# Routing chunks 4 and 5 as two groups instead of one

**Profiler page.** How to read it: one execution, slowest core, us unless ns; L and a number is a source line. 1 busy time by engine, 2 the same in 40 slices (tenths; PEclk the granted TensorE clock), 3 DMA queues, 4 the chain that set the end, 5 groups by cost and what they waited for, 6 DMA issues and landing times.

```text
span 638.2 us, 18074 instructions
## 1 busy us (share of the span) xinstructions
PE 569.3 (89%) x6773; PEld 436.3 (68%) x6871; DVE 491.9 (77%) x1133; ACT 430.6 (67%) x745; POOL 202.5 (32%) x186
## 2 busy tenths in 40 slices
PE   2565899999999997999999999999999998888884
PEld 1354577777777775777777777777777786765553
DVE  6999577787697875768787878787878877676587
ACT  2576798677777764777777677777776775655573
POOL 4787000020020383001102774202027743505440
PEclk9879799999999998999999999999999998999998
DMA  9700666884454444454544655544445512223431
GB/s 255 281 1 2 198 193 208 286 251 140 161 206 163 150 173 175 150 166 150 166 162 146 210 192 179 182 150 167 162 146 204 195 40 80 79 68 92 112 85 51
DMA packets 64645, 98.60 MB, mean 154 GB/s; under 512 B 4120, under 2 KB 45872, under 8 KB 64560
## 3 DMA queue, kind: packets, MB, share of 16 engines
q1 hardware_dynamic: 58592, 87.83, 41.3%
q0 software_dynamic: 3584, 7.35, 3.9%
q10 hardware_dynamic: 2384, 2.26, 1.3%
HBM read 80.63 MB, written 16.78 MB: 153 GB/s over the span
## 4 chain that ended last, share of the span: by engine, by line
PE 67%; issue 10%; DVE 10%; DVEq 5%; ACT 4%; POOL 4%; DMA 1%; ACTq 0%
PE ps_s L746 9%; PE ps_o L802 8%; PE ps_o L806 8%; PE ps_o L804 8%; PE ps_s L741 7%; PE ps_s L744 7%; PE ps_s L745 4%; POOL xs_rows L533 3%; PE ps_y L852 2%; PE ps_y L847 2%; PE ps_z L835 2%; PE ps_y L853 1%; PE ps_t L817 1%; PE ps_y L854 1%; DVE base L1335 1%
## 5 line engine op out<-in xcount | busy, mean ns | idle before, releaser
L620 ACT ACTIVATE e_f<-ps_s 128x512 f32<-128x512 f32 x256 | 152.4, 597 | 102.9 <-PE ps_s L746 100.7
L1115 DVE TENSOR_TENSOR e_l<-e_f,e_h 128x1024 bf16<-128x1024 f32 x128 | 159.5, 1246 | 76.8 <-ACT e_h L622 72.5
L806 PE MATMUL ps_o<-xa,e_l 128*128 128x129 f16 x1024 | 182.6, 222 | 0.0
L802 PE MATMUL ps_o<-xa,e_h 128*128 128x129 f16 x1024 | 182.4, 222 | 0.0
L804 PE MATMUL ps_o<-xl,e_h 128*128 128x128 bf16 x1024 | 182.2, 220 | 0.0
L622 ACT ACTIVATE e_h<-e_f 128x1024 f16<-128x1024 f32 x128 | 135.3, 1057 | 4.0
L802 PEld LDWEIGHTS ps_o<-xa,e_h 128*128 128x128 f16 x1024 | 100.6, 98 | 8.3 <-issue 2.5
L804 PEld LDWEIGHTS ps_o<-xl,e_h 128*128 128x128 f16 x1024 | 101.1, 99 | 5.9
L741 PE MATMUL ps_s<-mask_i,noedge 128*128 128x128 bf16 x1024 | 100.0, 221 | 3.1 <-ACT kqh L596 2.4
L533 POOL DMA_INDIRECT xs_rows<-w_in,idx x56 | 66.1, 1180 | 115.7 <-issue 115.7
L746 PE MATMUL ps_s<-kqh,kql 128*128 128x512 f16 x256 | 97.8, 382 | 5.1 <-issue 0.2
(11 more groups left out here) (211 smaller groups left out, 1035.4 us busy)
## 6 DMA issues: line engine op xcount, KB each, us to landing
adj_in<-in_adj_dram SPq DMA_DIRECT2D x32, 2048.0 KB, 8.9
xs_rows<-xs SPq DMA_DIRECT2D x18, 256.0 KB, 9.0
xs<-xs_rows SPq DMA_DIRECT2D x18, 256.0 KB, 3.0
ys_rows<-w_in SPq DMA_DIRECT2D x18, 256.0 KB, 2.5
base<-in_x_dram SPq DMA_DIRECT2D x4, 512.0 KB, 7.0
out_dram<-base SPq DMA_DIRECT2D x8, 256.0 KB, 2.6
w_in<-in_L_ffn_W_dram ACTq DMA_DIRECT2D x1, 1024.0 KB, 9.3
xs_rows<-w_in,idx POOLq DMA_INDIRECT x56
```

Source lines behind the costliest of these rows:

```text
L620: A.activation(e_f[:, n % 2, b * CH:(b + 1) * CH], ps_s[:, v % 3, :], ACT.Exp, scale=SC).then_inc(e_ok, 1)
L802: M.matmul(ps_o[:, s, 0:D + 1], e_h[:, u, w], tile(xa, j), start=False, stop=False, skip_group_check=True)
L806: mm = M.matmul(ps_o[:, s, 0:D + 1], e_l[:, u, w], tile(xa, j), start=False, stop=True, skip_group_check=True)
L1115: V.tensor_tensor(e_l[:, u], e_f[:, n % 2], e_h[:, u], ALU.subtract).then_inc(el_ok, 1)
```

**Starting point.**

- time, median of 3 runs: 642.45 us (640.76 to 642.71)
- the profiled execution: 639.96 us, its span 638.2 us
- PE (TensorE) busy: 569.3 us, 89%
- DVE (VectorE) busy: 491.9 us, 77%
- ACT (ScalarE) busy: 430.6 us, 67%
- POOL (GpSimd) busy: 202.5 us, 32%
- PE's share of the chain that ended last: 67%

**Task.**

```python
def layer(x, adj, ...):
    x = x + gnn(layernorm(x), adj, Wq, Wk)
    x = x + ffn(layernorm(x), Wg, bg, bias, W1, b1, W2, b2)

def gnn(f, adj, Wq, Wk):
    Qn, Kn = cos_normalize(f @ Wq.T), cos_normalize(f @ Wk.T)
    att = softmax(where(adj > 0, Kn @ Qn.T, NEG), axis=1)
    m = (sum(adj, 1) > 0)[:, None]
    return 0.5 * (m * (att @ f) + (1 - m) * f) + 0.5 * f

def ffn(x, ...):                          # 8 experts, hidden width 256
    v, i = top_k(x @ Wg + bg + bias, 2)
    combine = scatter of softmax(v) at i  # (rows, 8)
    y = relu(x @ W1[e] + b1[e]) @ W2[e] + b2[e]     for every e
    return sum over e of combine[:, e] * y[e]
```

**Modification.** The groups that are routed together are a tuple of chunk numbers. All tables that hang on it (tiles per group, first tile, steps, pieces) are computed from it as the kernel is built.

```diff
-    GROUPS = ((0, 1), (2, 3), (4, 5), (6,))
+    GROUPS = ((0, 1), (2, 3), (4,), (5,), (6,))
```

**Predicted.** TensorE was taken to bound the main loop, with the tail behind it wholly on the path to the end. Kernel before 642.45 + 24.0 (tail) - 5.5 (main loop) + 1.5 (routing) = 662.5 us, range 655 to 668.

**Outcome.** The kernel now needs 4.5% more time.

The kernel became slower: 668.87 us as the median of 4 runs (667.99 to 670.38), against 641.61 us for the kernel before in the same series (639.73 to 642.71). The ratio on record is 1.0446, 95% interval 1.042 to 1.0472 (the two medians by themselves give 1.0425). The profiled execution has a span of 667.1 us against 638.2.

What follows compares the result with a forecast made beforehand.

Steps and rivals of the forecast that it cites:

- The main cause: Tail behind the main loop: 33 tiles in place of 20, ending 13 steps later, all on the path to the end.
- The saving in the main loop: Main loop: 58 tiles in place of 64, at 1.0 us a tile or a bit less; six fewer save 5.5 us.
- one more routing: Chunk 5: one more count and routing, put at 1.5 us, like a 1.26 us TensorE stand at another hand-over.
- The dense part: After the tail: the dense part and its mixes keep order and length, still hiding the last group's gathers.
- Thirteen steps add 24.0 us: Tail: 13 further steps at 1.85 us, taken from 1.92 and 1.82 us per step in the kernel before.
- nothing else of weight: Tail: premise that it does one tile per step and no other work that matters; its end releases the dense chunk.
- the rate at which further tail steps would just pay for the tiles saved: Tail: strongest not-slower case, extra tiles overlapping down to 0.4 us, time about 642 us; chance of same 0.02.

**Why the time came out above the prediction.**

Forecast were 662.5 us with a range of 655 to 668; measured were 668.9. The direction held and the loss was under-sized: 20 us forecast, 27.3 measured.

**The main cause, as forecast.** The tail is the part behind the main loop: one expert tile per step and no attention work to share the step with. It went from 20 to 33 steps. Splitting chunks 4 and 5 made 30 tiles of 23, and chunk 4's tiles ran one per step in chunk 7 where the old group ran two, so six tiles left the main loop too; of the 13 new tail steps seven are for added tiles and six for moved ones. The tail went from 42.0 to 76.0 us, +34.0, and nothing else grew by over 1 us. Two runs show that it is the steps in the tail that cost, and not padding and routing wherever they stand. With two tiles per step again in chunk 7, which shortens the tail to 22 steps and keeps all 91 tiles and all five groups, the kernel took 657.1 us. And the kernel before, with its 84 tiles, took 655.1 us in place of 641.3 when it was only held to one tile per step there, which gives it a tail of 29 steps.

**The saving in the main loop: held.** Six tiles fewer at 0.9 us, less 1.5 us for one more routing, were to give 4.0 us. Chunks 1 to 7 took 4.9 us less. The low clock in this stage (6.8 us before, 3.4 after) isn't the reason: three other kernels with the same main loop had 6.8 to 10.2 us of it and took 4.6 to 5.0 us less. The routing wasn't measured by itself. Eleven tiles more in the main loop of the changed kernel cost 10.3 us and nine fewer in that of the kernel before gave 10.1, so a tile is 0.94 to 1.12 us, and six of them less the 4.9 leave 0.7 to 1.8 us for it, an estimate.

**The dense part: held.** It was to keep its length, and took 36.9 in place of 36.1 us.

**The step that failed: "Thirteen steps add 24.0 us", as the whole growth of the tail.** The rate of 1.85 us per step was read from the kernel before and taken to carry over, on the premise that the tail does one tile per step "and nothing else of weight". As the cost of the steps alone it did: when VectorE's work for chunk 7, which also runs in the tail, was moved behind VectorE's evictions (the copies that free TensorE's PSUM bank after each piece of up to four tiles), the changed kernel had no stand of TensorE over 1.0 us and no low clock in its tail. The tail then took 65.2 us, 23.2 more than before, and the kernel 658.5 us, 18.9 more than the kernel before in the same series. What was left out is the other 10.8 us of the tail (76.0 - 65.2), and it comes from that other work. The new schedule ends its pieces of tiles at other steps, and there VectorE had chunk 7's residual and statistics, its normalising, or its gate ranking standing ahead of the eviction. Two parts make up the 10.8 us:

- TensorE stood 12.6 us for evictions in the changed kernel and 7.3 us in the one with the work moved, the longest stand 3.7 and 1.0 us: 5.3 us.
- After three such stands (3.7, 1.8 and 2.8 us) the clock was at its lower level, 17.1 us in all and none in the tail with the work moved. Where further matmuls without a use filled the first and third stand, the low stretches behind these two did not come, and the steps there were 2.2 and 2.4 us shorter. The second stretch was half as long; its three steps took 6.1 us, and 5.5 in the kernel with the work moved, so it cost 0.6 us. Together 5.2 us. That leaves 0.3 of the 10.8 us without a name.

The mean step of the old tail hid this, since there the pieces ended at other steps: 5.1 us of such stands, none over 1.0 us, and no low clock. The hint stood in the profile all the same. In the tail before VectorE did the same work for chunk 7 between its evictions, and in the main loop before, the clock was at 0.56 and 0.59 from 538 to 542 us, right after TensorE had been busy 0.84 of 2 us (us; PE, PEld, DVE, ACT, POOL busy; granted clock; DMA):

```profile
536.00:538.00 2.00, 0.84 (x10) 0.57 (x11) 1.53 (x2) 0.28 (x1) 1.02 (x1) 1.00 0.52 128
538.00:540.00 2.00, 2.00 (x23) 2.00 (x22) 0.80 (x3) 1.14 (x4) 0.00 (x0) 0.56 0.12 31
540.00:542.00 2.00, 1.97 (x18) 1.77 (x17) 1.50 (x8) 0.66 (x2) 0.00 (x0) 0.59 0.00 0
```

One slip changed nothing: the rate at which further tail steps would just pay for the tiles saved was given as 0.4 us a step, from the 5.5 us alone. With the forecast's own 1.5 us for the routing it is 4.0 us over 13 steps, 0.3 us.

The Trainium skill, "TensorE: Matmul & The Clock Gate", section "What's actually happening", says that the array's clock is gated at half rate unless recent activity releases it, and that only the half and the full rate occur. The trace agrees: windows within a low stretch show 0.50, and 1.00 outside of it. The same page of the Trainium skill, section "HAM oscillation — how this bites in real kernels", tells of waits that drop the clock so that the next burst starts slow, and counts half of the low time as lost. For the 17.1 us of the changed kernel that would be 8.6 us, an estimate by that section; measured were 5.2. The steps show why it is less: one without a wait took 2.67 us at the low clock in place of 1.5, while one that ended in a wait for an eviction took 2.40 us at either clock, with 0.4 us of standing in place of 0.9.

**What to carry to other kernels.**

Work that is moved from a place where it overlaps to a place where it runs alone costs its full latency chain, here 1.8 us a tile (23.2 us over 13) against 0.9 to 1.1: count first how many units a change of grouping leaves for the end. When a schedule is built from tables, a change of one of them also moves the handshakes against every fixed piece of work of the other engines; list for each buffer release which work stands ahead of it in its engine's order, in the new schedule and not in the old. A long stand of TensorE is priced with the low-clock stretch behind it: here stands of 1.8, 3.7 and 2.8 us cost 0.6, 2.2 and 2.4 us more that way.

**What the runs showed of the hardware.**

- After stands of 3.7, 1.8 and 2.8 us in the changed kernel, and of 2.1 us in the one in which chunk 7's statistics were moved by two steps, the granted clock was at 0.50 for some 3 to 7 us, though TensorE was busy again at once. In the low stretch the start-to-start distance of two matmuls of 128 columns was 0.11 us in place of 0.06, and a plain tail step took 2.67 in place of 1.5 us. The stand of 1.8 us came when the first low stretch had just ended.
- Idle time spread thin need not do this: in the kernel with VectorE's work moved behind the evictions TensorE was idle for 11.9 of the tail's 65 us, in stands of 1.0 us or less, and the clock stayed full. But it can: with fillers in two of the stands the clock fell at 620 us behind stands of 0.9 and 0.7 us, and in the kernel before held to one tile per step in chunk 7 it fell at 608 us behind stands of 0.9 and 0.7 us. What set these apart stays open.
- Filler matmuls in a stand kept the clock up where they were put, but not elsewhere, so they aren't a remedy by themselves: 26 of them gained 2.0 us, and moving VectorE's work gained 8.4, if each kernel is taken by its distance to the kernel before in its own series (27.3 us without either, 25.3 and 18.9).
